# Paired heads on row halves of TensorE, with three score banks, one bank of state sums and the query copies on ScalarE

### Which function is being tuned?

```python
# state-space block, per sequence
dt = softplus(dt_r @ W_dt + b_dt)                    # [l, 256]
dA = exp(dt[:, :, None] * A)                         # [l, 256, 16]
dBx = dt[:, :, None] * Bm[:, None, :] * xs[..., None]
h = dA_t * h + dBx_t;  y = (h * C_t).sum(-1)         # scan over l
out = ((y + xs * D) * silu(res)) @ W_out
x = x + ga * out
# attention block, per sequence, on the normed x
q = einsum('btc,hdc->bhtd', x, Wq)                   # 16 heads, d = 64
k = einsum('btc,hdc->bhtd', x, Wk)
v = einsum('bthe,bted->bhtd', mix_v, proj_v)         # two chosen experts of 8
probs = softmax(q * 64 ** -0.5 @ k^T)
attn = probs @ v
x = x + gb * einsum('bthe,bthd,efd->btf', mask_o, attn, Wo)
```

### What was edited?

The weights Wq and Wk are kept apart, transposed, with the 64 channels of an even head on rows 0 to 63 and of the odd head on rows 64 to 127. One projection step now makes the queries and the keys of two heads, and the scores of both heads are computed in one step, on 64 rows each, by matmuls that alternate between the row halves, every second slot. The scores have three banks where they had two. The bank comes from the state sums: the chunks now go through all states of the first half of the channels and then of the second, so that one bank of sums is enough, with a step "half" on VectorE between. B and C rows are loaded for every chunk, where one load served two. ScalarE copies queries and keys out; VectorE did that for the queries. The projection stands ahead of the other steps of its slot.

```diff
         d_skip = sb("d_skip", [P, HALF])
-        m_qk = sb("m_qk", [P, H, DM])
+        wq_t = sb("wq_t", [P, H // 2, P])
+        wk_t = sb("wk_t", [P, H // 2, P])
         wv_t = sb("wv_t", [P, NE * DH])
         wg_t = sb("wg_t", [P, 2, NE, H])
         wo_t = sb("wo_t", [DH, NE, DM])
...
-        Y = [bank("Y0"), bank("Y1")]
-        S = [bank("S0"), bank("S1")]
+        Y = bank("Y")
+        S = [bank("S0"), bank("S1"), bank("S2")]
         Q, PT, O, X = bank("Q"), bank("PT"), bank("O"), bank("X")
 
 
...
-        s_bb = [sig("bb0", 64), sig("bb1", 64)]
-        s_cb = [sig("cb0", 64), sig("cb1", 64)]
+        s_bb = [sig("bb0", 128), sig("bb1", 128)]
+        s_cb = [sig("cb0", 128), sig("cb1", 128)]
         s_dA, s_bm, s_scan, s_cm, s_nr = sig("dA", NCH), sig("bm", NCH), sig("scan", NCH), sig("cm", NCH), sig("nr", NCH)
 
...
             plan(t + 4.5 if c < NCH - 1 else 31.0, ("M1", "sum", c))
+        plan(19.5, ("M1", "half"))
         for e in ENGINES:
             PLAN[e].sort(key=lambda entry: entry[0])
...
                      (c_stage, c_in), (wmod_stage, wmod),
-                     (wq_stage, Wq.rearrange("h d c -> d h c")), (wk_stage, Wk.rearrange("h d c -> d h c")),
+                     (wq_stage, Wq.rearrange("(a e) d c -> (e d) a c", e=2)), (wk_stage, Wk.rearrange("(a e) d c -> (e d) a c", e=2)),
                      (wv_stage, Wv.rearrange("(a e) d c -> (e d) a c", e=2)),
                      (ws_stage, Ws.rearrange("h e c -> (h e) c")), (wd_stage, Wd.rearrange("h e c -> (h e) c")),
                      (wo_stage, Wo.rearrange("e f d -> f e d"))]
...
                     sp.dma_start(bc_dram[k], xdbl[RK:RK + 2 * NS, :]).then_inc(s_bcw.sem, 16)
                 elif (stage, name) == ("M1", "chunk"):
-                    if a[0] % 2 == 0:
-                        g = a[0] // 2
-                        rows = bc_dram[k, 2 * g:2 * g + 2, :]
-                        if g == 0:
-
-                            sp.wait_ge(s_dtx.sem, s_dtx.at(k, 1))
-                        else:
-                            sp.wait_ge(s_bm.sem, s_bm.at(k, 2 * (g - 1)))
-                        sp.dma_start(Bb[:, g % 2], grow(rows, 0, P)).then_inc(s_bb[g % 2].sem, 16)
-                        rows = bc_dram[k, NS + 2 * g:NS + 2 * g + 2, :]
-                        sp.wait_ge(s_cm.sem, s_cm.at(k, 2 * (g - 1)))
-                        sp.dma_start(Cb[:, g % 2], grow(rows, 0, P)).then_inc(s_cb[g % 2].sem, 16)
+                    c = a[0]
+                    g = c % (NCH // 2)
+                    rows = bc_dram[k, 2 * g:2 * g + 2, :]
+                    if c == 0:
+
+                        sp.wait_ge(s_dtx.sem, s_dtx.at(k, 1))
+                    else:
+                        sp.wait_ge(s_bm.sem, s_bm.at(k, c - 1))
+                    sp.dma_start(Bb[:, c % 2], grow(rows, 0, P)).then_inc(s_bb[c % 2].sem, 16)
+                    rows = bc_dram[k, NS + 2 * g:NS + 2 * g + 2, :]
+                    sp.wait_ge(s_cm.sem, s_cm.at(k, c - 1))
+                    sp.dma_start(Cb[:, c % 2], grow(rows, 0, P)).then_inc(s_cb[c % 2].sem, 16)
                 elif (stage, name) == ("M2", "gate"):
                     if isinstance(k, int) and k == 0:
...
                 pe.wait_ge(su_act.sem, su_act.at(0, 5 + i))
+                stage, a0 = (wq_stage, wk_stage)[i // 2], 4 * (i % 2)
                 for j in range(4):
-                    last = nc.tensor.matmul(X[:, j * P:(j + 1) * P], wq_stage[:, 4 * i + j, :], wk_stage[:, 4 * i + j, :],
-                                            start=True, stop=True)
+                    last = nc.tensor.transpose(X[:, j * P:(j + 1) * P], stage[:, a0 + j, :], ident)
                 last.then_inc(su_pe.sem, 1)
 
...
                 elif (stage, name) == ("M1", "sum"):
                     c = a[0]
-                    m = c % 2
-                    if c < 2:
-                        pe.wait_ge(s_y1.sem, s_y1.at(k, m - 1))
+                    m, g = divmod(c, NCH // 2)
+                    if g == 0:
+                        pe.wait_ge(s_y1.sem, s_y1.at(k, m))
                     pe.wait_ge(s_cm.sem, s_cm.at(k, c + 1))
                     for j in range(2):
-                        last = nc.tensor.matmul(Y[m][:, :], ident, bx[:, c % 3, j, :], start=(c < 2 and j == 0),
-                                                stop=(c >= NCH - 2 and j == 1))
+                        last = nc.tensor.matmul(Y[:, :], ident, bx[:, c % 3, j, :], start=(g == 0 and j == 0),
+                                                stop=(g == NCH // 2 - 1 and j == 1))
                     last.then_inc(s_nr.sem, 1)
                 elif (stage, name) == ("M2", "project"):
...
 
             def project_q(k, n):
 
-                s, h = divmod(2 * n, H)
+                s, a = divmod(n, H // 2)
                 if n == 0:
                     pe.wait_ge(s_hT2.sem, s_hT2.at(k, 1))
                 pe.wait_ge(s_qs.sem, s_qs.at(k, n))
-                for j in range(2):
-                    last = nc.tensor.matmul(Q[:, j * L:(j + 1) * L], m_qk[:, h + j, :], hT2[:, s * L:(s + 1) * L],
+                for j, w in enumerate((wq_t, wk_t)):
+                    last = nc.tensor.matmul(Q[:, j * L:(j + 1) * L], w[:, a, :], hT2[:, s * L:(s + 1) * L],
                                             start=True, stop=True)
                 last.then_inc(s_q.sem, 1)
 
-            def scores(k, i):
-                s = i // H
-                pe.wait_ge(s_qs.sem, s_qs.at(k, i // 2 + 1))
-                pe.wait_ge(s_ex.sem, s_ex.at(k, i - 1))
+            def scores(k, n):
+
+                pe.wait_ge(s_qs.sem, s_qs.at(k, n + 1))
+                pe.wait_ge(s_ex.sem, s_ex.at(k, 2 * n - 1 if n else 0))
                 for it in range(2):
-                    last = nc.tensor.matmul(S[i % 2][:, it * L:(it + 1) * L], qs[:, i // 2 % 2, i % 2, it * P:(it + 1) * P],
-                                            hT2[:, s * L:(s + 1) * L], start=True, stop=True)
-                last.then_inc(s_sc.sem, 1)
+                    for e in range(2):
+                        rows = slice(e * DH, (e + 1) * DH)
+                        last = nc.tensor.matmul(S[(2 * n + e) % 3][:, it * L:(it + 1) * L], qs[rows, n % 2, 0, it * P:(it + 1) * P],
+                                                qs[rows, n % 2, 1, :], start=True, stop=True)
+                        if it:
+                            last.then_inc(s_sc.sem, 1)
 
             def turn_probs(k, i):
...
                         turn_probs(k, i)
-                        if i + 2 < SLOTS:
-                            scores(k, i + 2)
+                        if i % 2 == 0 and i + 2 < SLOTS:
+                            scores(k, i // 2 + 1)
+                        if i % 2 == 0 and i + 4 < SLOTS:
+                            project_q(k, i // 2 + 2)
                     if follow and i == SLOTS - 1:
                         scores(k + 1, 0)
+                    if follow and i >= SLOTS - 2:
+                        project_q(k + 1, i - (SLOTS - 2))
                     for stage, *a in steps("tensor", i):
                         if has(stage, b):
                             step(b, stage, *a)
                     if heads:
                         if i % 2 == 0 and i:
                             attend(k, i // 2 - 1)
-                        if i % 2 == 0 and i + 4 < SLOTS:
-                            project_q(k, i // 2 + 2)
-                    if follow and i >= SLOTS - 2:
-                        project_q(k + 1, i - (SLOTS - 2))
                     for stage, *a in steps("tensor", i + 0.5):
                         if has(stage, b):
                             step(b, stage, *a)
-                if follow:
-                    scores(k + 1, 1)
                 if heads:
                     attend(k, SLOTS // 2 - 1)
...
-                nc.scalar.activation(m_qk[:, 4 * i:4 * i + 4, :].rearrange("p e f -> p (e f)"), X[:, :], ACT.Copy,
-                                     scale=float(DH) ** -0.5).then_inc(su_act.sem, 1)
+                w, a0 = (wq_t, wk_t)[i // 2], 4 * (i % 2)
+                nc.scalar.activation(w[:, a0:a0 + 4, :].rearrange("p a f -> p (a f)"), X[:, :], ACT.Copy,
+                                     scale=(float(DH) ** -0.5, 1.0)[i // 2]).then_inc(su_act.sem, 1)
             act.wait_ge(su_pe.sem, su_pe.at(0, 10))
...
                     c = a[0]
-                    g, m = divmod(c, 2)
+                    m, g = divmod(c, NCH // 2)
                     if c == 0:
...
                 for it in range(2):
-                    last = nc.scalar.activation(Pm[:, i % 2, it, :], S[i % 2][:, it * L:(it + 1) * L], ACT.Exp,
+                    last = nc.scalar.activation(Pm[:, i % 2, it, :], S[i % 3][:, it * L:(it + 1) * L], ACT.Exp,
                                                 bias=nmax[:, i % 2, it:it + 1], accum_out=lsum[:, s, it, h:h + 1])
                 last.then_inc(s_ex.sem, 1)
+
+            def copy_q(k, n):
```

(45 more changed lines are left out.)

### What did one profiled run look like?

The page is one execution under the profiler, slowest core; times in us unless marked ns, Lnnn a source line. Parts: engine busy times, 40 slices in busy tenths (PEclk is TensorE's granted clock), DMA queues, the critical chain, the costliest instruction groups (busy, mean ns, idle before and its releaser), DMA issues. The chain is left out here.

```text
span 1798.3 us, 23830 instructions
## 1 busy us (share of the span) xinstructions
PE 1414.1 (79%) x7419; PEld 943.1 (52%) x7419; DVE 1230.9 (68%) x1496; ACT 848.5 (47%) x2062; POOL 214.2 (12%) x68
## 2 busy tenths in 40 slices
PE   3356566888988888888878888788988898888985
PEld 2012243556655555556555656466555665666664
DVE  0399898797869776987769775977688676323220
ACT  1323322544655455644565555645564455445652
POOL 0000030013010320113010300122011301120000
PEclk9868757898999999999999999999999999899996
DMA  3031334344452551544353532446263444344122
GB/s 68 22 126 57 114 91 113 91 106 128 90 105 86 131 131 43 136 103 128 68 127 96 135 95 55 129 109 143 50 141 85 122 99 77 68 90 70 37 42 46
DMA packets 242730, 168.62 MB, mean 94 GB/s; under 512 B 175280, under 2 KB 212384, under 8 KB 242592
## 3 DMA queue, kind: packets, MB, share of 16 engines
q1 hardware_dynamic: 76192, 124.97, 22.6%
q10 hardware_dynamic: 166400, 41.95, 16.9%
HBM read 120.21 MB, written 46.68 MB: 93 GB/s over the span
## 5 line engine op out<-in xcount | busy, mean ns | idle before, releaser
L1120 DVE TENSOR_REDUCE nmax<-S 128x2 f32<-128x512 f32 x256 | 175.6, 686 | 309.9 <-PE S L607 309.6
L524 PE MATMUL Y<-bx,cst 128*128 128x512 f32 x512 | 284.4, 684 | 49.4 <-DVE bx L1017 49.4
L607 PE MATMUL S<-hT,qs 128*128 128x256 f32 x1024 | 288.5, 407 | 36.0 <-DVE qs L1115 36.0
L1010 DVE TENSOR_TENSOR_SCAN bx<-dA,bx 128x1024 f32<-128x1024 f32 x128 | 303.2, 2369 | 13.2
L837 ACT ACTIVATE Pm<-S,nmax 128x256 f32<-128x256 f32 x512 | 236.7, 471 | 91.6 <-DVE nmax L1120 79.3
L744 ACT ACTIVATE dA<-dt,a_neg 128x510 f32<-128x510 f32 x256 | 169.8, 716 | 128.0 <-DVE bx L1010 86.6
L607 PEld LDWEIGHTS S<-hT,qs 128*128 128x128 f32 x1024 | 187.9, 204 | 61.6 <-DVE qs L1115 41.9
L616 PE MATMUL PT<-cst,Pm 128*128 128x128 f32 x1024 | 168.7, 290 | 56.5 <-ACT PTs L844 54.9
L844 ACT ACTIVATE PTs<-PT 128x512 f32<-128x512 f32 x256 | 154.3, 603 | 122.2 <-PE PT L616 65.8
L1169 POOL TENSOR_TENSOR bd<-mixT,cst 128x2048 f32<-128x2048 f32 x32 | 132.6, 4143 | 580.5 <-DVE mixT L1076 365.3
L524 PEld LDWEIGHTS Y<-bx,cst 128*128 128x128 f32 x512 | 109.2, 221 | 174.8 <-issue 122.4
(11 more groups left out here) (124 smaller groups left out, 1522.9 us busy)
## 6 DMA issues: line engine op xcount, KB each, us to landing
Bb<-bc_rows SPq DMA_DIRECT2D x64, 512.0 KB, 4.6
Cb<-bc_rows SPq DMA_DIRECT2D x64, 512.0 KB, 5.9
mixed_rows<-V SPq DMA_DIRECT2D x64, 256.0 KB, 2.2
v<-mixed_rows ACTq DMA_DIRECT2D x64, 256.0 KB, 6.3
attn_rows<-attn SPq DMA_DIRECT2D x64, 256.0 KB, 2.5
A2b<-attn_rows ACTq DMA_DIRECT2D x64, 256.0 KB, 6.5
proj_rows<-V SPq DMA_DIRECT2D x32, 256.0 KB, 2.1
P<-proj_rows ACTq DMA_DIRECT2D x32, 256.0 KB, 6.5
```

The source lines that it names most:

```text
L524: last = nc.tensor.matmul(Y[m][:, :], ident, bx[:, c % 3, j, :], start=(c < 2 and j == 0), stop=(c >= NCH - 2 and j == 1))
L607: last = nc.tensor.matmul(S[i % 2][:, it * L:(it + 1) * L], qs[:, i // 2 % 2, i % 2, it * P:(it + 1) * P], hT2[:, s * L:(s + 1) * L], star ...
L1010: nc.vector.tensor_tensor_scan(flat, dA[:, c % 2].rearrange("p j s t -> p (j s t)"), flat, 0.0, ALU.mult, ALU.add).then_inc(s_scan.sem, 1)
L1120: nc.vector.tensor_reduce(nmax[:, i % 2, :], S[i % 2][:, :].rearrange("p (i j) -> p i j", i=2), AX.X, ALU.max, negate=True).then_inc(s_mx. ...
```

### What were the times without the change?

| | before |
|---|---|
| median of 3 runs | 1792.11 us |
| profiled execution | 1800.12 us, span 1798.3 us |
| PE (matmul) busy | 1414.1 us, 79% |
| DVE busy | 1230.9 us, 68% |
| ACT busy | 848.5 us, 47% |
| POOL busy | 214.2 us, 12% |
| granted TensorE clock, mean | 0.906 of full speed |
| DMA | 168.62 MB, mean 94 GB/s |

### What did the forecast say?

The prediction took the kernel as bound by TensorE's in-order queue, coupled to VectorE and ScalarE by the score chain. It summed 1792 - 130 + 17 = 1679, rounded to 1680 us, range 1635 to 1740.

### Did it help?

New time over old: 1.0967, so slower.

The changed kernel takes 1969.7 us (median of 4, 1965.7 to 1973.69) against 1793.82 us for the kernel before on the same chip: a ratio of 1.0967, 95% interval [1.0906, 1.1028]. It is 9.7% slower where 6% faster was forecast. The profiled execution has a span of 1968.9 us and a mean granted TensorE clock of 0.829, against 0.906 before. All times here are medians of executions in the faster of two states; one execution of the last experiment (1914.9 us) was in the slower state and is left out.

The account below looks back on a forecast made before the run.

Parts of the forecast that it names:

- Less work on TensorE, as the fullest queue, is less time: 90% of the 144 us saved reach the end: TensorE's queue: some 90% of 144 us saved on scores reaches the end, 130 us, since VectorE's work shrinks too.
- Three banks let the odd head's scores be ready early, which takes waits off VectorE: Score banks: the odd head's scores are ready early, so VectorE waits less for scores; no size of its own given.
- Row halves run side by side and save 144 us: Score matmuls on TensorE: 64-row halves overlap as column halves do, so scores fall by about 144 us, 18 a round.
- ScalarE has room for 77 us of copies: ScalarE: it gains 128 copies of about 603 ns, 77 us, and has room; VectorE loses 87.3 us of query copies.
- The state part costs 17 us: State sums and loads: 12 us of TensorE waits for VectorE in mid-round, 5 us in the fill for doubled loads.
- The way to the other side: Score matmuls: row halves run in sequence, saving nothing; loads and mid-round wait cost 5 us a round: about 1830 us; slower 0.05.

Follow-up runs that it names:

- the last experiment: The changed kernel with the copies of queries and keys put back on VectorE at their earlier places, all else changed: 1890.4 us, ratio 1.0528.

### Why was the prediction wrong?

The forecast was 1680 us, and the kernel took 1969.7 us, 176 us more than the 1793.8 us before. The main cause is that the scores of two heads are computed together in every second slot of TensorE's queue (a slot is the stretch of one head; a round has 32). With all score matmuls on 128 rows, and all else as in the changed kernel, this alone is worth 160 us: 2011.7 us with two heads in every second slot, 1851.5 us with one head in each.

**Less work on TensorE, as the fullest queue, is less time: 90% of the 144 us saved reach the end.** This step failed. TensorE was the fullest engine (167 of 200 us), but what a round lasts is set by how its work lies between the waits for other engines. The scores were not only load: in the odd slots they filled TensorE's queue while GpSimd made a block matrix of mixing weights, and they kept the clock up. In one odd slot of the changed kernel TensorE waited 3.42 us for that matrix in place of 0.87 us, its next 16 mixing matmuls took 3.65 us in place of 1.97 us, and VectorE waited 10.14 us for scores that stand behind them. Of the 2.55 us longer wait, 0.87 us is the missing scores and 1.68 us a longer operation of GpSimd, which there ran into a scan of VectorE. With full rows and one head in each slot the wait was 0.87 us again and the matmuls took 1.97 us. Of the 165 us between the profiled executions with and without pairs, on full rows, 70 us is TensorE busy longer with the same matmuls, at a granted clock of 0.855 in place of 0.884, and 95 us is idle time, of which the waits for GpSimd's matrix are only 25 us (58.0 against 33.0 us).

The clock of the changed kernel was 0.829, against 0.906 before: 673 us in place of 338 us at the lower of its levels, 1.2 GHz. Of these 335 us more, 155 us come with the pairs (585 against 430 us on full rows) and 88 us with the row halves (673 against 585 us); the remaining 92 us came with the copies, banks, products and the state part (430 against 338 us). The Trainium skill, page "TensorE: Matmul & The Clock Gate", section "HAM oscillation — how this bites in real kernels", describes such a loop, there with waits for DMAs: a wait between groups of matmuls puts the clock back to half rate, and the next group starts slow. The trace agrees in that the group behind the 3.42 us wait is the slow one. The last wait alone does not decide it: in the next odd slot TensorE had waits of 1.50 and 1.95 us with 0.65 us of work between, and its mixing took 3.65 us; in the same slot of the kernel before it had 1.5 us of scores and other work, then a wait of 2.14 us, and its mixing took 1.97 us.

**Three banks let the odd head's scores be ready early, which takes waits off VectorE.** This went the other way. The odd head's scores are early, but the even head's next ones come only in the next even slot, and VectorE takes them in order, with the state chunks behind them. Its waits for scores rose from 309.6 to 530.4 us. On full rows they are 565.6 us with pairs and 444.0 us with one head in each slot; they do not go back to 309.6 us, and part of that must be the 87.3 us of copies that VectorE no longer makes. How much of the 160 us comes by these waits of VectorE, how much by the light odd slots of TensorE and how much by the collisions of GpSimd with VectorE's scans (11 scans drawn out with pairs, 1 without) was not separated; all three shrink when the scores return to every slot.

**Row halves run side by side and save 144 us.** The halves do run side by side, but the size was off. At the full clock a step of scores takes 1.07 us to the next group for two heads (1075.66 to 1076.73 us), where one head took 0.87 us; entering it costs 0.08 us more. That is 2 x 0.87 - 1.07 - 0.08 = 0.59 us for two heads, 128 times 76 us. Halves that overlap fully would save 0.87 us for two heads, 128 times 111 us; the 144 us also counted score time at the lower clock level. What is lacking from 0.87 to 0.59 us is the change between 128 and 64 rows, 0.27 us a step, measured in the kernel before with unpaired 64-row scores, which took 1877.0 us. The Trainium skill, page "TensorEngine Tiling (Array Packing)", section "Tiling Modes", says that a change of the tiling mode drains the engine; this case's 0.27 us agrees, though no run tells a drain from another cost of the change. Of the 76 us, and of the 130 us that the sum counted on, 42 us reached the end: 2011.7 us with full rows, 1969.7 us with halves, which spend the 88 us more at the lower level.

**ScalarE has room for 77 us of copies.** The copies cost 76.5 us there, as said, but each stands between the exponentials and the copies that give TensorE its banks back. With them on VectorE the kernel took 1890.4 us, 79 us less. ScalarE was busy 47% of the time, and that share said nothing of this. This 79 us and the 160 us overlap: with the copies on VectorE, all that was changed beyond the state part costs 1890.4 - 1828.2 = 62 us.

**The state part costs 17 us.** Right in kind, off in size: the one bank of sums, the new order of the chunks and the doubled B and C loads alone made the kernel before 37 us slower, 1828.2 us. The sums' wait for VectorE between the two channel halves was 7.6 us, less than the 12 us allowed. The loads cost more than 5 us: they hold up the stores that ScalarE's refetch waits for, and the wait of TensorE for ScalarE's copies of the probabilities rose from 54.9 to 79.6 us.

One chain of runs leads from before to after: 1791 before; + 37 state part = 1828; + 23 copies on ScalarE, banks and separate products = 1851; + 160 two heads in every second slot = 2012; - 42 row halves = 1970 us. The order of the steps is chosen, each ratio behind them is known to about 0.006 or 10 us, and in another order the copies and the pairs would share the loss otherwise. The three banks and the separate products were not run alone.

**The way to the other side** that was named, row halves that do not run together plus 5 us a round for the loads and the wait in mid-round, gave 1830 us, 38 us of loss where 176 us came. The 5 us a round were near what the state part cost, but the halves do run together, and pairs and copies were left out.

### What carries over to other kernels?

When several engines take turns through in-order queues, a group of matmuls that others wait for, or that covers another engine's latency, is worth more than its duration: merging two such groups halves how often they come, however cheap the merged one is. Before moving work, list for each slot what TensorE does while it waits for the other engines, and where the next input of each engine stands in its queue. A gain on TensorE that opens gaps can be lost twice, where the clock falls behind the gap, as here.

### What did the runs show of the hardware?

- Alternating between matmuls on 128 and on 64 rows is not free: 0.09 us on the way in and 0.18 us on the way out of each group, at the full clock.
- With the scores on 64 rows and nothing else changed, TensorE was busy 82% of the time in place of 79% and its mean granted clock was still lower, 0.882 against 0.906. Why was not tested.
- Two matmuls on different row halves, writing to different banks, do overlap: 8 instructions in 1.14 us where 4 on full rows take 1.03 us.
- GpSimd's operation on 128x2048 elements and VectorE's scan hold each other up; the one that starts second is drawn out. The 5.35 us operation above began 0.39 us after a scan and ended 3.45 us after that scan's end (1082.78 us), where one that met no scan took 3.67 us. A scan that begins within such an operation takes 5.57 us in place of 2.29 us; this befell 9 scans of the changed kernel and 3 of the kernel before. VectorE's row maxima and query copies within the operation at 1002.00 us kept their 0.69 and 0.68 us.

```profile
1080.49 2.29 DVE L1026 TENSOR_TENSOR_SCAN bx<-dA,bx 128x1024 f32<-128x1024 f32 x1
...
1098.76 4.32 POOL L1178 TENSOR_TENSOR bd<-mixT,cst 128x2048 f32<-128x2048 f32 x1 [1.49 <-PE X L562]
...
1099.66 5.57 DVE L1026 TENSOR_TENSOR_SCAN bx<-dA,bx 128x1024 f32<-128x1024 f32 x1
```
